# Node filter of a graph network: rows in runs of four, and the inverse root written straight into the output row

## The chip, the cores and the metric

The kernel runs on one core of a Trainium2 chip. The metric is the device time of one execution in microseconds (us). In the profile PE is TensorE's matmul, PEld its weight load, DVE is VectorE, ACT ScalarE, POOL GpSimd, and SP the engine that issues the plain DMAs.

## The reference

Four graph layers over 100,000 nodes of 128 features and 50,000 edges, sorted by target. Each layer adds to x its result on h = relu(layernorm(x)). The change concerns the second half of the second layer, the filter:

```
h    = x @ W_in2f.T + b_in2f
Wij  = ssp(f_ij @ W_f1.T + b_f1) @ W_f2.T + b_f2        # ssp(a) = softplus(a) - log 2
agg  = segment_sum(h[dst] * Wij * edge_weight, src)     # one row per node
out  = ssp(agg @ W_o1.T + b_o1) @ W_o2.T + b_o2
x    = x + out
```

A later layer needs deg_inv_sqrt = rsqrt(max(degree, 1)) of each node, with one added to the degree for the node itself. The filter's sums carry the count of edges in a further column, so the inverse root is made here and travels with the node's row.

## The kernel before, in words

The kernel is a sequence of passes, each a block of five programs (one an engine) that meet at semaphores only. The names of passes used below: the first and second pass (first layer), the edge filter, the node filter, the linear pass and the last pass. All but the node filter stay as they are.

The node filter (`filter_nodes`) goes over the 100,000 rows in 196 steps of T = 4 tiles of P = 128 rows, 512 rows a step; the last step has 160. A row of `sums` and of `out` has W = 132 numbers (528 bytes: 128 features, then column AUX = 128 for the count or the inverse root, and padding), a row of the table of x has 128 (512 bytes). Step i does this:

- SP loads the sums into `agg` and x into `x`, and at the end stores `y`, each as one DMA per step (`move`, L866). In a tile of 512 rows, row t * 128 + p goes to partition p, place t.
- TensorE turns agg (`turn`, L980); ScalarE copies that to SBUF (`copy_sums`, L942); TensorE multiplies by W_o1 (`first`, L987).
- VectorE makes z = max(a + b, 0) (`positive`, L912); ScalarE makes abs, exp and ln (`soften`, L950, L952, L954); VectorE joins both to ssp (`soften`, L919); TensorE multiplies by W_o2 (`second`, L994).
- GpSimd adds the bias to x (`add_bias`, L894).
- VectorE counts (`count`, L906: degree from column AUX of agg); ScalarE takes the logarithm (`log_degree`, L960) and exp(-0.5 ln) (`root`, L966) into a buffer `inv_root`; VectorE copies that into column AUX of `y` (L927) and adds the product and x into the rest of y (L928); both are `finish`.

`agg`, `x`, `y` and `inv_root` have 4 slots, slot i % 4 for step i; the other buffers and the PSUM banks have 2. Every engine works in rounds: in round r it does its pieces in a written order, each for step r - lag. A negative lag is ahead. The orders are

```
SP    load_sums -2, load_x 2, store 6
POOL  add_bias 0
DVE   positive 2, finish 5, count 0, soften 3
ACT   copy_sums 1, root 2, log_degree 1, soften 2
PE    second 4, first 1, turn 0
```

An engine does not pass a piece whose wait is not met. load_x(i) waits for finish(i-4), store(i) for finish(i). finish(i) waits for second(i), the bias, the root and for the store of i-4, which used the same slot of y. root(i) waits for the logarithm and, for its slot of `inv_root`, for finish(i-4). The wait for a store is a wait on the semaphore that its DMA raises when it has landed.

Of the kernel before, what the change touches and what calls it, by code (L numbers as in the profile page):

```python
# [8 lines left out]
ALU, ACT, AX = mybir.AluOpType, mybir.ActivationFunctionType, mybir.AxisListType  # L9

P = 128
N, D = 100000, 128
E, R = 50000, 20
W = D + 4
AUX = D
# [9 lines left out]
T = 4  # L25
# [29 lines left out]
def take(eng, sem, n):  # L55

    eng.wait_ge(sem, n)
    eng.nop().then_inc(sem, -n)  # L58
# [17 lines left out]
class Kernel:  # L76
# [3 lines left out]
    def sb(self, name, shape, dt=FP32):  # L80
        return self.ctx.enter_context(self.nc.sbuf_tensor(name, shape, dt))
# [727 lines left out]
def filter_nodes(k, a, name, table, sums, out):  # L809
# [5 lines left out]
    sb = k.own  # L815
    agg, x, y = sb("agg", [P, 4, T, W]), sb("x", [P, 4, T, D]), sb("y", [P, 4, T, W])
    agg_t, z, soft, ssp = (sb(n, [P, 2, T, P]) for n in ("agg_t", "z", "soft", "ssp"))
    degree, lnd, inv_root = sb("degree", [P, 2, T]), sb("lnd", [P, 2, T]), sb("inv_root", [P, 4, T])
    s_agg, s_x = [k.sem(f"{name}_agg{s}") for s in range(4)], [k.sem(f"{name}_x{s}") for s in range(4)]
    s_stored = [k.sem(f"{name}_stored{s}") for s in range(4)]  # L820
    (s_turned, s_agg_t, s_first, s_z, s_soft, s_act, s_ssp, s_second, s_biased, s_out, s_degree, s_lnd, s_root, s_pad) = (
        k.sem(f"{name}_{n}") for n in (
            "turned", "agg_t", "first", "z", "soft", "act", "ssp", "second", "biased", "out", "degree", "lnd", "root", "pad"))
    rest = N - (STEPS - 1) * T * P

    def bank(ps, s):
        return ps[:, T * (s % 2):T * (s % 2) + T, :]
# [4 lines left out]
    def known(i, least):  # L832

        return not isinstance(i, int) or i >= least
# [4 lines left out]

    def uses(i, s, slots):  # L840

        return (i - s % slots) * (16 // slots) + 16 + (16 if isinstance(i, int) and i == STEPS - 1 else 0)

    def every_round(eng, stages):

# [11 lines left out]

    def move(sp, tile, s, rows, i, sem, width, store=False):

        if isinstance(i, int) and i == STEPS - 1:  # L860
            lo = i * T * P
            parts = [(tile[:, s, 0, 0:width], rows[lo:lo + P, 0:width]), (tile[0:rest - P, s, 1, 0:width], rows[lo + P:N, 0:width])]
        else:
            parts = [(tile[:, s, :, 0:width], rows[bass.ds(i * T * P, T * P), 0:width].rearrange("(t p) w -> p t w", p=P))]
        for on_chip, dram in parts:
            sp.dma_start(*((dram, on_chip) if store else (on_chip, dram))).then_inc(sem, 16)  # L866

    with nc.Block() as block:
        @block.sync
        def _(sp):  # L870
            def load_sums(i, s):
                if known(i, 4):
                    sp.wait_ge(s_turned, i - 3)
                    sp.wait_ge(s_degree, i - 3)
                move(sp, agg, s, sums, i, s_agg[s], W)

            def load_x(i, s):
                if known(i, 4):
                    sp.wait_ge(s_out, i - 3)
                move(sp, x, s, table, i, s_x[s], D)  # L880

            def store(i, s):
                sp.wait_ge(s_out, i + 1)
                move(sp, y, s, out, i, s_stored[s], W, store=True)

            every_round(sp, ((-2, load_sums), (2, load_x), (6, store)))
            for s in range(4):
                sp.wait_ge(s_stored[s], uses(STEPS - 4 + s, s, 4))

        @block.gpsimd  # L890
        def _(pool):
            def add_bias(i, s):
                take(pool, s_x[s], 32 if isinstance(i, int) and i == STEPS - 1 else 16)
                pool.tensor_tensor(x[:, s, :, :], x[:, s, :, :], k.B["L1_gnn_b_o2"].unsqueeze(1).to_broadcast([P, T, D]), ALU.add).then_inc(s_biased, 1)  # L894
            every_round(pool, ((0, add_bias),))

        @block.vector
        def _(dve):
            v = nc.vector

            def count(i, s):
                dve.wait_ge(s_agg[s], uses(i, s, 4))
                if known(i, 2):
                    dve.wait_ge(s_lnd, i - 1)

                v.tensor_scalar(degree[:, s % 2, :], agg[:, s, :, AUX], 1.0, 1.0, ALU.add, ALU.max).then_inc(s_degree, 1)  # L906

            def positive(i, s):
                dve.wait_ge(s_first, i + 1)
                if known(i, 2):  # L910
                    dve.wait_ge(s_ssp, i - 1)
                v.tensor_scalar(flat(z[:, s % 2, :, :]), flat(bank(k.ps_b, s)), k.o1_bias[:, 0:1], 0.0, ALU.add, ALU.max).then_inc(s_z, 1)  # L912

            def soften(i, s):
                dve.wait_ge(s_act, i + 1)
                dve.wait_ge(s_z, i + 1)
                if known(i, 2):
                    dve.wait_ge(s_second, i - 1)
                v.scalar_tensor_tensor(ssp[:, s % 2, :, :], z[:, s % 2, :, :], -LOG2, soft[:, s % 2, :, :], ALU.add, ALU.add).then_inc(s_ssp, 1)  # L919

            def finish(i, s):
                dve.wait_ge(s_second, i + 1)
                dve.wait_ge(s_biased, i + 1)
                dve.wait_ge(s_root, i + 1)
                if known(i, 4):
                    dve.wait_ge(s_stored[s], uses(i - 4, s, 4))
                v.tensor_copy(y[:, s, :, AUX], inv_root[:, s, :])  # L927
                v.tensor_tensor(y[:, s, :, 0:D], bank(k.ps_c, s), x[:, s, :, :], ALU.add).then_inc(s_out, 1)  # L928

            v.memset(y[:, :, :, D:W], 0.0).then_inc(s_pad, 1)  # L930
            dve.wait_ge(s_pad, 1)
            every_round(dve, ((2, positive), (5, finish), (0, count), (3, soften)))

        @block.scalar
        def _(act):
            sc = nc.scalar

            def copy_sums(i, s):
                act.wait_ge(s_turned, i + 1)
                if known(i, 2):  # L940
                    act.wait_ge(s_first, i - 1)
                sc.activation(agg_t[:, s % 2, :, :], bank(k.ps_a, s), ACT.Copy).then_inc(s_agg_t, 1)  # L942

            def soften(i, s):
                what = flat(soft[:, s % 2, :, :])
                act.wait_ge(s_first, i + 1)
                act.wait_ge(s_z, i + 1)
                if known(i, 2):
                    act.wait_ge(s_ssp, i - 1)
                sc.activation(what, flat(bank(k.ps_b, s)), ACT.Abs, bias=k.o1_bias[:, 0:1]).then_inc(s_soft, 1)  # L950
                act.wait_ge(s_soft, 2 * i + 1)
                sc.activation(what, what, ACT.Exp, scale=-1.0).then_inc(s_soft, 1)  # L952
                act.wait_ge(s_soft, 2 * i + 2)
                sc.activation(what, what, ACT.Ln, bias=1.0).then_inc(s_act, 1)  # L954

            def log_degree(i, s):
                act.wait_ge(s_degree, i + 1)
                if known(i, 2):
                    act.wait_ge(s_root, i - 1)
                sc.activation(lnd[:, s % 2, :], degree[:, s % 2, :], ACT.Ln).then_inc(s_lnd, 1)  # L960

            def root(i, s):
                act.wait_ge(s_lnd, i + 1)
                if known(i, 4):
                    act.wait_ge(s_out, i - 3)
                sc.activation(inv_root[:, s, :], lnd[:, s % 2, :], ACT.Exp, scale=-0.5).then_inc(s_root, 1)  # L966

            sc.preload_act_table_set("natural_log_exp_and_others")
            every_round(act, ((1, copy_sums), (2, root), (1, log_degree), (2, soften)))

        @block.tensor
        def _(pe):
            t = nc.tensor

            def turn(i, s):
                pe.wait_ge(s_agg[s], uses(i, s, 4))
                if known(i, 2):
                    pe.wait_ge(s_agg_t, i - 1)
                for j in range(T):
                    last = t.transpose(bank(k.ps_a, s)[:, j, :], agg[:, s, j, 0:D], k.ident[:, :])  # L980
                last.then_inc(s_turned, 1)

            def first(i, s):
                pe.wait_ge(s_agg_t, i + 1)
                if known(i, 2):
                    pe.wait_ge(s_act, i - 1)
                t.matmul(flat(bank(k.ps_b, s)), k.W["L1_gnn_W_o1"], flat(agg_t[:, s % 2, :, :]), start=True, stop=True).then_inc(s_first, 1)  # L987

            def second(i, s):
                pe.wait_ge(s_ssp, i + 1)  # L990
                if known(i, 2):
                    pe.wait_ge(s_out, i - 1)
                for j in range(T):
                    last = t.matmul(bank(k.ps_c, s)[:, j, :], ssp[:, s % 2, j, :], k.W["L1_gnn_W_o2"], start=True, stop=True)  # L994
                last.then_inc(s_second, 1)
            every_round(pe, ((4, second), (1, first), (0, turn)))
# [1048 lines left out]
```

## Time and profile before

| | |
|---|---|
| median of 3 runs | 4840.45 us (4839.67 to 4844.76) |
| the profiled execution | 4842.99 us, its span 4841.2 us |
| busy, share of the span | PE 87%, DVE 81%, ACT 63%, POOL 67% |
| granted TensorE clock, mean | 0.887 |
| the node filter, first to last z | 2998.4 to 3524.2 us of the span |

The profile is one execution. Its span runs from the first to the last instruction. The node filter is a ninth of it; shares over the span say little of it, so the rows below are taken from that stage.

### The profile page before, as it was taken

What the parts mean: (1) busy time and instruction counts of PE and PEld (TensorE: products, weight loads), DVE (VectorE), ACT (ScalarE), POOL (GpSimd) and SP (SyncE); (2) the same over time, 40 slices, a digit from 0 to 9 for tenths busy, and PEclk for the clock granted to TensorE, in tenths of its full rate; (3) what the DMA queues carried; (4) which work ended last, traced back from release to release, by engine and by line L of the source; (5) the groups of instructions that cost most, each with busy time, mean ns of one, the idle gap of its engine ahead of it and who ended that gap; (6) DMA issues with size and microseconds to landing.
All of it is one profiled execution on the core that took longest, in us unless ns stands there. A gap on an engine that the chain in (4) does not pass through costs nothing. (4 is left out here: it accounts for less than half of the span.)

```text
span 4841.2 us, 125232 instructions
## 1 busy us (share of the span) xinstructions
PE 4195.8 (87%) x28688; PEld 3616.5 (75%) x28689; DVE 3929.2 (81%) x13164; ACT 3067.3 (63%) x8460; POOL 3232.8 (67%) x3407
## 2 busy tenths in 40 slices
PE   1899999899999777777777775999969999969998
PEld 1899999799999755666656663666658888858886
DVE  4899999466666588888888884999969999958887
ACT  0899999444444355555555553999955555558886
POOL 1777776466666278888888884444478888657774
PEclk7899999899999877666677666999979999989999
DMA  1677777688888544444444444999958888879997
GB/s 57 196 245 245 245 245 240 172 246 242 243 243 243 151 66 65 64 64 63 65 65 64 64 65 85 299 299 299 298 123 197 196 196 196 191 178 250 249 249 192
DMA packets 1472493, 865.87 MB, mean 179 GB/s; under 512 B 136140, under 2 KB 1415919, under 8 KB 1472343
## 3 DMA queue, kind: packets, MB, share of 16 engines
q1 hardware_dynamic: 1353175, 707.52, 52.9%
q0 software_dynamic: 119168, 156.70, 19.2%
q8 instruction: 52, 0.85, 0.1%
q14 instruction: 98, 0.80, 0.1%
HBM read 525.25 MB, written 338.63 MB: 178 GB/s over the span
## 5 line engine op out<-in xcount | busy, mean ns | idle before, releaser
L1245 DVE TENSOR_TENSOR select<-lane,place 128x1024 f32<-128x1024 f32 x784 | 955.1, 1219 | 22.6 <-PEq L118 14.8
L614 POOL DMA_INDIRECT sums<-summed,sidx x392 | 633.2, 1615 | 147.9 <-issue 117.0
L1539 POOL DMA_INDIRECT stage<-table,src_col x392 | 435.8, 1112 | 300.5 <-PE ps_a L1609 198.7
L1318 POOL DMA_INDIRECT stage<-x,src_col x392 | 445.2, 1136 | 278.0 <-issue 140.3
L1693 POOL DMA_INDIRECT stage<-table,src_col x392 | 496.0, 1265 | 100.6 <-issue 82.6
L606 POOL DMA_INDIRECT rows<-table,dst_col x392 | 398.8, 1017 | 200.8 <-issue 115.8
L729 ACT ACTIVATE h<-rows,shift,rstd 128x128 f32<-128x128 f32 x392 | 171.8, 485 | 548.4 <-DVE shift L646 548.4
L1901 POOL DMA_INDIRECT stage<-table,src_col x392 | 406.6, 1037 | 130.8 <-issue 129.0
L1477 PE MATMUL ps_c<-ring,select 128*128 x3136 | 479.1, 275 | 0.0
L1631 PE MATMUL ps_c<-ring,select 128*128 x3136 | 478.2, 275 | 0.0
L1854 PEld LDWEIGHTS ps_c<-ring,select 128*128 128x128 f32 x3136 | 382.0, 192 | 95.2 <-issue 95.2
L1965 PEld LDWEIGHTS ps_c<-ring,select 128*128 128x128 f32 x3136 | 382.3, 192 | 94.3 <-issue 94.3
L894 POOL TENSOR_TENSOR x<-x,bias 128x512 f32<-128x512 f32 x196 | 257.4, 1313 | 290.2 <-POOLq L58 290.2
L774 PE MATMUL ps_a<-ident,h 128*128 128x128 f32 x392 | 148.3, 387 | 323.9 <-ACT h L729 322.8
L1477 PEld LDWEIGHTS ps_c<-ring,select 128*128 128x128 f32 x3136 | 414.1, 192 | 0.0
L1631 PEld LDWEIGHTS ps_c<-ring,select 128*128 128x128 f32 x3136 | 413.2, 192 | 0.0
L1587 ACT ACTIVATE ring<-ps_sum,share_col 128x128 f32 (+1 forms) x392 | 122.9, 364 | 413.3 <-PE ps_sum L1617 413.3
L1854 PE MATMUL ps_c<-ring,select 128*128 x3136 | 382.9, 275 | 0.4 <-DVE select L1245 0.4
L1965 PE MATMUL ps_c<-ring,select 128*128 x3136 | 383.0, 275 | 0.0
L1562 DVE TENSOR_TENSOR y<-ps_c,res 128x512 f32<-128x512 f32 x196 | 135.6, 692 | 285.5 <-PE ps_c L1631 285.5
L803 PE MATMUL ps_sum<-msg,same 128*128 128x132 f32 x1568 | 349.3, 396 | 17.4 <-DVE msg L694 16.7
L803 PEld LDWEIGHTS ps_sum<-msg,same 128*128 128x128 f32 x1568 | 325.4, 302 | 33.7 <-DVE msg L694 18.1
(237 smaller groups left out, 11990.1 us busy)
## 6 DMA issues: line engine op xcount, KB each, us to landing
table<-y SPq DMA_DIRECT2D x390, 264.0 KB, 5.3
node_x<-table SPq DMA_DIRECT2D x390, 264.0 KB, 4.0
table<-y SPq DMA_DIRECT2D x390, 256.0 KB, 2.7
sums<-zeros SPq DMA_DIRECT2D x195, 264.0 KB
agg<-sums SPq DMA_DIRECT2D x195, 264.0 KB, 5.2
node_x<-x SPq DMA_DIRECT2D x195, 256.0 KB, 3.0
node_x<-table SPq DMA_DIRECT2D x195, 256.0 KB, 3.5
res<-x SPq DMA_DIRECT2D x195, 256.0 KB, 3.1
```

The costliest lines, as they stand in the source:

```text
L606: pool.indirect_dma_start(out=rows[:, s, q, :], out_offset=None, in_=table, in_offset=bass.IndirectOffsetOnAxis(ap=k.dst_col[:, i * 2 + q: ...
L614: pool.indirect_dma_start(out=sums, out_offset=bass.IndirectOffsetOnAxis(ap=sidx[:, s, q:q + 1], axis=0), in_=summed[:, s, q, :], in_offse ...
L803: last = t.matmul(k.ps_sum[:, s % 2, q * W:(q + 1) * W], same[:, s % 2, c, q * P:(q + 1) * P], msg[:, s % 2, c, :], start=(c == 0), stop=( ...
L1245: return v.tensor_tensor(select[:, slot, :, :], k.lane[:, :].unsqueeze(1).to_broadcast([P, T * B, P]), k.place[:, bass.ds(i * T * B, T * B ...
L1318: pool.indirect_dma_start(out=stage[:, s, q, :], out_offset=None, in_=table, in_offset=bass.IndirectOffsetOnAxis(ap=k.src_col[:, e * B + q ...
L1477: last = t.matmul(where[:, j, :], select[:, s % 4, j * B + q, :], ring[:, bass.ds(places[j * B + q], D)], start=False, stop=(q == B - 1))
L1539: pool.indirect_dma_start(out=stage[:, s, q, :], out_offset=None, in_=table, in_offset=bass.IndirectOffsetOnAxis(ap=k.src_col[:, e * B + q ...
L1631: last = t.matmul(where[:, j, :], select[:, s % 4, j * B + q, :], ring[:, bass.ds(places[j * B + q], D)], start=False, stop=(q == B - 1))
L1693: pool.indirect_dma_start(out=stage[:, s, q, :], out_offset=None, in_=table, in_offset=bass.IndirectOffsetOnAxis(ap=k.src_col[:, e * B + q ...
L1854: last = t.matmul(where[:, j, :], select[:, s % 4, j * B + q, :], ring[:, bass.ds(places[j * B + q], D)], start=False, stop=(q == B - 1 an ...
L1901: pool.indirect_dma_start(out=stage[:, s, q, :], out_offset=None, in_=table, in_offset=bass.IndirectOffsetOnAxis(ap=k.src_col[:, e * B + q ...
L1965: last = t.matmul(where[:, j, :], select[:, s % 4, j * B + q, :], ring[:, bass.ds(places[j * B + q], D)], start=False, stop=(q == B - 1 an ...
```

## The change

Each partition now moves four rows that follow one another in memory: row 4 p + t of a step goes to partition p, place t, so one run is 2,112 bytes (sums, out) or 2,048 (x). The last step, with 160 rows, becomes one DMA over 40 partitions. The buffer `inv_root` and the copy by VectorE are dropped: ScalarE's root writes column AUX of y itself. For that, root waits until the padding of y is set (s_pad, once) and until the store of i-4 has landed, and the store waits for root too. finish keeps its wait for the store of i-4 and loses the one for root.

```diff
-    degree, lnd, inv_root = sb("degree", [P, 2, T]), sb("lnd", [P, 2, T]), sb("inv_root", [P, 4, T])
+    degree, lnd = sb("degree", [P, 2, T]), sb("lnd", [P, 2, T])
...
-        return (i - s % slots) * (16 // slots) + 16 + (16 if isinstance(i, int) and i == STEPS - 1 else 0)
+        return (i - s % slots) * (16 // slots) + 16
...
     def move(sp, tile, s, rows, i, sem, width, store=False):
-        if isinstance(i, int) and i == STEPS - 1:
-            lo = i * T * P
-            parts = [(tile[:, s, 0, 0:width], rows[lo:lo + P, 0:width]), (tile[0:rest - P, s, 1, 0:width], rows[lo + P:N, 0:width])]
-        else:
-            parts = [(tile[:, s, :, 0:width], rows[bass.ds(i * T * P, T * P), 0:width].rearrange("(t p) w -> p t w", p=P))]
-        for on_chip, dram in parts:
-            sp.dma_start(*((dram, on_chip) if store else (on_chip, dram))).then_inc(sem, 16)
+        n = rest if isinstance(i, int) and i == STEPS - 1 else T * P
+        on_chip = tile[0:n // T, s, :, 0:width]
+        dram = rows[bass.ds(i * T * P, n), 0:width].rearrange("(p t) w -> p t w", t=T)
+        sp.dma_start(*((dram, on_chip) if store else (on_chip, dram))).then_inc(sem, 16)
...
             def store(i, s):
                 sp.wait_ge(s_out, i + 1)
+                sp.wait_ge(s_root, i + 1)
                 move(sp, y, s, out, i, s_stored[s], W, store=True)
...
             def finish(i, s):
                 dve.wait_ge(s_second, i + 1)
                 dve.wait_ge(s_biased, i + 1)
-                dve.wait_ge(s_root, i + 1)
                 if known(i, 4):
                     dve.wait_ge(s_stored[s], uses(i - 4, s, 4))
-                v.tensor_copy(y[:, s, :, AUX], inv_root[:, s, :])
                 v.tensor_tensor(y[:, s, :, 0:D], bank(k.ps_c, s), x[:, s, :, :], ALU.add).then_inc(s_out, 1)
...
             def root(i, s):
                 act.wait_ge(s_lnd, i + 1)
+                act.wait_ge(s_pad, 1)
                 if known(i, 4):
-                    act.wait_ge(s_out, i - 3)
-                sc.activation(inv_root[:, s, :], lnd[:, s % 2, :], ACT.Exp, scale=-0.5).then_inc(s_root, 1)
+                    act.wait_ge(s_stored[s], uses(i - 4, s, 4))
+                sc.activation(y[:, s, :, AUX], lnd[:, s % 2, :], ACT.Exp, scale=-0.5).then_inc(s_root, 1)
```

## Rows read from the trace of the kernel before

**Rows 1.** Windows, node and edge filter: engines' busy us; TensorE clock, DMA share, GB/s

```profile
3100.00:3200.00 100.00, 92.80 (x524) 63.91 (x523) 96.74 (x189) 95.57 (x224) 48.33 (x38) 1.00 1.17 299
2000.00:2100.00 100.00, 77.84 (x337) 62.19 (x336) 81.77 (x371) 51.94 (x153) 81.41 (x62) 0.65 0.45 65
```

**Rows 2.** Single lines: ns min/median/max, first and last start, forms

```profile
L912 DVE TENSOR_SCALAR z<-ps_b,o_bias x196: 749/751/752, 2998.4 to 3524.2; 128x512 f32<-128x512 f32 x196
L927 DVE COPY y<-inv_root x196: 158/614/1267, 3009.4 to 3531.0; 128x4 f32<-128x4 f32 x196
L906 DVE TENSOR_SCALAR degree<-agg x196: 151/153/1005, 2994.5 to 3521.0; 128x4 f32<-128x4 f32 x196
L919 DVE SCALAR_TENSOR_TENSOR ssp<-z,soft x196: 675/678/1777, 3002.7 to 3528.6; 128x512 f32<-128x512 f32 x196
```

**Rows 3.** Timeline, node filter, steady stretch: start us, us, engine, line

```profile
3301.31 0.68 DVE L928 TENSOR_TENSOR y<-ps_c,x 128x512 f32<-128x512 f32 x1
...
3302.71 1.28 POOL L894 TENSOR_TENSOR x<-x,bias 128x512 f32<-128x512 f32 x1 [1.34 <-POOLq L58]
...
3303.22 0.20 ACT L966 ACTIVATE inv_root<-lnd 128x4 f32<-128x4 f32 x1
...
3303.43 0.58 DVE L927 COPY y<-inv_root 128x4 f32<-128x4 f32 x1
...
3303.71 0.55 SPq L866 DMA_DIRECT2D table<-y  x1
...
3305.92 1.27 POOL L894 TENSOR_TENSOR x<-x,bias 128x512 f32<-128x512 f32 x1 [1.93 <-POOLq L58]
3305.98 1.24 DVE L927 COPY y<-inv_root 128x4 f32<-128x4 f32 x1
```

**Rows 4.** Timeline, node filter, just after its fill

```profile
3009.50 0.68 DVE L928 TENSOR_TENSOR y<-ps_c,x 128x512 f32<-128x512 f32 x1
...
3010.21 0.37 SPq L866 DMA_DIRECT2D x<-table  x1
...
3010.63 0.51 SPq L866 DMA_DIRECT2D table<-y  x1
...
3011.80 0.58 ACT L942 ACTIVATE agg_t<-ps_a 128x512 f32<-128x512 f32 x1
...
3012.28 0.20 ACT L966 ACTIVATE inv_root<-lnd 128x4 f32<-128x4 f32 x1
...
3012.43 1.13 PE L987 MATMUL ps_b<-agg_t,wt 128*128 128x512 f32 x2
...
3013.60 0.75 DVE L912 TENSOR_SCALAR z<-ps_b,o_bias 128x512 f32<-128x512 f32 x1 [0.31 <-PE ps_b L987]
...
3014.26 1.03 DVE L927 COPY y<-inv_root 128x4 f32<-128x4 f32 x1
3014.38 0.58 ACT L942 ACTIVATE agg_t<-ps_a 128x512 f32<-128x512 f32 x1
3014.86 0.19 ACT L966 ACTIVATE inv_root<-lnd 128x4 f32<-128x4 f32 x1
```

**Rows 5.** DMA issues, node filter, steady: count, KB each, median us to landing

```profile
table<-y SPq DMA_DIRECT2D x149, 264.0 KB, 5.3
```

**Rows 6.** DMA issues, node filter, its tail

```profile
table<-y SPq DMA_DIRECT2D x4, 264.0 KB, 2.8
```

**Rows 7.** DMA issues: stores of the first, second and linear pass, in this order

```profile
table<-y SPq DMA_DIRECT2D x26, 256.0 KB, 3.3
...
table<-y SPq DMA_DIRECT2D x53, 256.0 KB, 2.5
...
table<-y SPq DMA_DIRECT2D x73, 264.0 KB, 4.8
```

**Rows 8.** DMA issues, node filter, its fill: the first store

```profile
table<-y SPq DMA_DIRECT2D x1, 264.0 KB, 4.8
```

**Rows 9.** The page: GB/s in 40 slices of the span

```profile
GB/s 57 196 245 245 245 245 240 172 246 242 243 243 243 151 66 65 64 64 63 65 65 64 64 65 85 299 299 299 298 123 197 196 196 196 191 178 250 249 249 192
```

More of the change, by code:

```diff
@@ L824, in filter_nodes @@
     rest = N - (STEPS - 1) * T * P
+    assert rest % T == 0
     def bank(ps, s):
@@ L892, in add_bias @@
             def add_bias(i, s):
-                take(pool, s_x[s], 32 if isinstance(i, int) and i == STEPS - 1 else 16)
+                take(pool, s_x[s], 16)
                 pool.tensor_tensor(x[:, s, :, :], x[:, s, :, :], k.B["L1_gnn_b_o2"].unsqueeze(1).to_broadcast([P, T, D]), ALU.add).then_inc(s_biased, 1)
```

## The prediction

> **What bounds the kernel now.** I read the windows view first, for a steady stretch of the stage that the change touches: VectorE is busy 97 us of 100, ScalarE 96, TensorE 93 at a granted clock of 1.00, and the DMA engines carry 299 GB/s at a share above 1 [rows 1]. From the first to the last z there are 3524.2 - 2998.4 = 525.8 us for 195 rounds, 2.696 us a round [rows 2]; what lies outside this stage keeps its time. So no engine has much to give, and the question is which one has its time for a bad reason.
>
> The views of single lines answer that for VectorE. The copy of the inverse root into y moves 128x4 elements and takes 614 ns at the median, though 158 at the least; the count, of the same size, takes 153 [rows 2]. The timeline shows why: the copy that starts at 3303.43 ends at 3304.01, and GpSimd's bias add ends at 3303.99; the next starts at 3305.98 and ends at 3307.22, the add at 3307.19 [rows 3]. Whenever it starts, the copy ends with GpSimd's add. The Trainium skill, page "SBUF — State Buffer", section "Who interferes with whom", has it that a copy from SBUF to SBUF can lock a port pair that GpSimd shares, and that whoever comes second waits out the other's whole instruction; the trace agrees with it, within 0.03 us.
>
> Then the chain of one round of ScalarE without a stall. From one root to the next, with no idle time on ScalarE, it takes 14.86 - 12.28 = 2.58 us (of times from 3000 us on) [rows 4]: the floor of a round, whatever VectorE is spared.
>
> **The change part by part.** *The copy goes.* VectorE was held there by GpSimd for 614 - 158 = 456 ns in a median round [rows 2]. z, ssp, y and the count by themselves are 0.75 + 0.68 + 0.68 + 0.15 = 2.26 us [rows 2, 4], so the next limit is ScalarE's 2.58. With nothing added, the gain would be (2.696 - 2.58) x 195 = 23 us. The stall may move on to the count or to ssp, which come next on VectorE: their longest took 1.005 and 1.777 us, 0.85 and 1.1 over their medians [rows 2]. The time that VectorE then has over covers it: some 0.8 us in a round of 3.05, as comes out below. So I cost it at nothing; without that cover it would be 0.3 us where it falls.
>
> *The three transfers get runs of 2,112 or 2,048 bytes* instead of 528 or 512, with the same bytes. Today a store lands 5.3 us after its issue, beside 2.8 us in the tail of the same stage, where the stores run almost alone [rows 5, 6]. Nobody waits for that now, so a shorter landing alone gains nothing: the loads are issued rounds ahead and finish waits for the store of four steps earlier.
>
> *The wait moves.* This is the part that decides. root writes into y now, so it must wait until store(i-4), the last user of that slot, has landed. finish had that wait at lag 5; root has it at lag 2. finish(i) runs in VectorE's round i+5, the store is issued behind it, and root(i+4) runs in ScalarE's round i+6. In the trace, y at 3301.31 ends at 3301.99 and its store is issued at 3303.71; ScalarE's next root, at 3303.22, is the one four steps on [rows 3], and it ran before that store was even issued. Landing 5.3 us later, at 3309.0, it would have come 5.8 us late. Behind root stand, on ScalarE, the logarithm, the three activations of soften and the next copy_sums; for these wait VectorE's ssp, TensorE's second and first, and so the next z and the next finish. It is a closed loop, so a round becomes as long as the loop allows. Over three rounds, with each piece at its unstalled time [rows 4]:
>
> - root(i+1) to copy_sums(i+3), the first piece of ScalarE's next round: 14.38 - 12.28 = 2.10.
> - copy_sums(i+3) through TensorE's first to z(i+3): 13.60 - 11.80 = 1.80. finish(i) stands behind z(i+3) in VectorE's order.
> - z to the instruction after it, 14.26 - 13.60 = 0.66; y itself 0.68, from 9.50 to 10.18; from there to the issue of the x load, which stands ahead of the store on SP's queue, 10.21 - 10.18 = 0.03; and to the store's issue 10.63 - 10.21 = 0.42.
> - ScalarE's waking, and the second wait that the store and the root now have: the trace shows no such step alone; below, 0; above, 0.1, since y's end to SP's issue is 0.03. I take 0.06.
> - the landing L of the store, and then root(i+4).
>
> The sum is 5.75 + L for three rounds, so a round is (5.75 + L) / 3, and not under 2.58. Equal to today's 2.696 is L = 2.34. At most 2.0 would hide the wait wholly.
>
> *What L will be* is the one unknown, as no store of 2,112-byte runs here has a measured landing. Below: 2.5 us for 256 KB in the second pass, and 2.8 in this stage's tail [rows 6, 7]. Above: today's 5.3 [rows 5]; 4.8 for the stage's first store, in the fill, right behind an x load [rows 8]; and 4.8 in the linear pass [rows 7]. In between: 3.3 in the first pass [rows 7], where SP also issues a load of 256 KB just ahead of each store, at about 245 GB/s [rows 9]. The case is nearest to that row: a store behind a 256 KB load, and 264 + 256 + 264 = 784 KB a round, 803,000 bytes, which in 3.05 us is 263 GB/s. Fewer packets speak for less, the short gap and the 4.8 of the fill for more. I take 3.4. Then a round is 9.15 / 3 = 3.05 us.
>
> The Trainium skill, page "DMA: Bandwidth & Descriptors", section "Anatomy of one DMA", speaks against the change: a DMA's semaphore can't fire before its last byte is confirmed, and HBM is the slowest target. By its fit of about 2.0 us and bytes over 436 GB/s, given there for the other kind of queue, a store would land in 2.6 us (an estimate), a round would be 2.79 and the kernel some 18 us slower; the tail's 2.8 is near it, the steady 5.3 is not.
>
> *The rest* costs nothing that counts: the last step's two transfers become one, three issues fewer at the end, under 1 us at 0.4 to 0.5 each [rows 4], if they counted at all; VectorE loses one wait. root writes four elements a partition as before.
>
> *The sum.* (3.05 - 2.696) x 195 = 69 us more. The profiled execution took 4842.99 us, with a span of 4841.2 and 1.8 us around it; it stands 2.5 us above the median of 4840.45. So 4842.99 + 69 = 4912 in the profile's terms, and 4909 against the median.
>
> **The rivals.**
>
> *The wait is hidden and the freed VectorE decides (the other side).* Place: root's wait. Point: L under 2.34, and the whole gain at 2.0 or less. For it: the copy's stall is real [rows 2, 3], and longer runs mean fewer of them. Against: no full store in the rows lands under 2.5 us [rows 5 to 8]. It would give 2.58 a round, 23 us less, 4818. The lock rule of the Trainium skill, named above, would by itself send the time this way, since it gives VectorE its stall back.
>
> *The store doesn't queue behind the x load.* L = 2.3 to 2.7, as in the second pass and the tail. A round of 2.68 to 2.82, from -3 to +24 us, 4838 to 4864: no change, or just slower.
>
> *The landing stays what it is.* L = 4.6 to 5.3: 3.45 to 3.68 a round, +147 to +192 us, 4987 to 5032. For it: fill and linear pass [rows 7, 8]. Against: rounds of 3 us ask for less traffic than the DMA engines carry now, so what stands in front of a store should shrink.
>
> *TensorE's clock falls as well.* It is busy 92.8% of 2.696, 2.5 us a round; of 3.05 that is 82%. The clock is 1.00 at 93% busy, and 0.65 in the stretch of the edge filter where TensorE was busy 78% [rows 1]. At 0.65 the two matmuls of first, 1.13 us of the loop [rows 4], would take 1.74, 0.2 us more a round, 39 us on top: 4948.
>
> **How the numbers follow.** About 0.2% (10 us) is what a measurement can tell from no change. The chances: the loop with L from 2.7 to 4.4 (with or without part of the clock's fall) 0.64; not queued 0.16, of which 0.09 falls within 10 us and 0.07 above; landing stays long or the clock falls wholly 0.14; hidden 0.06. So faster 0.06, same 0.09, slower 0.85. I predict 4909. The likeliest case alone spans 2.82 to 3.38 a round, 4864 to 4974. The range goes from 4842, which leaves out the hidden case and part of the no-change one, to 4985, which leaves out most of the long landings: together just under 0.2.
>
> **What the changed kernel's profile would show.** No copy on VectorE, and GpSimd's add no longer stretching it: right for the first step. ScalarE idle before the root, released by the store's DMA, 0.3 to 0.6 us a round, and busy 83 to 90% of the stage: the loop. z to z at about 3.05 us. Landing of the store 3 to 4 us, and packets of the stage a quarter of today's. Wrong would be: no idle time before the root and ScalarE near 100% (the wait is hidden), a landing under 2.4 us, a granted clock well below 1.00 with matmuls of first above 1.1 us, or idle time on VectorE at the count or at ssp that GpSimd's add ends.

## The result, and the profile after

The changed kernel takes 4974.7 us at the median (4966.0 to 4976.8), the kernel before 4840.1 in the same comparison: a ratio of 1.0274, with a 95% interval of 1.0257 to 1.029. It is slower by 134.6 us. The forecast was slower, 4909, in a range of 4842 to 4985: the direction and the range hold, but the loss is twice the one that I worked out (135 against 69).

First the windows view of the changed kernel, two steady stretches of the node filter, with the columns of [rows 1].

```profile
3100.00:3200.00 100.00, 73.97 (x420) 51.95 (x418) 67.71 (x120) 77.79 (x176) 40.16 (x29) 1.00 0.80 235
3300.00:3400.00 100.00, 73.70 (x420) 51.87 (x418) 68.19 (x119) 78.37 (x179) 39.92 (x30) 1.00 0.80 238
```

Every engine lost work per time against [rows 1]: VectorE went from 97 to 68 us of 100, ScalarE from 96 to 78, TensorE from 93 to 74, and the DMA engines from 299 to 236 GB/s. Nothing is full any more. Something that none of these rows counts as work sets the round, so the next view is who waits for whom, from 3100 to 3600 us (us in total, times, longest).

```profile
PE ps_b L985 <- ACT agg_t L939: 133.0, 140, 2.0
PEld ps_b L985 <- ACT agg_t L939: 124.6, 110, 2.2
DVE z L911 <- PE ps_b L985: 108.8, 127, 1.1
ACT y L964 <- DMA table<-y: 99.3, 127, 1.7
```

Read from the bottom: ScalarE's root (L964) waits for the DMA of the store, 99 us in all, in 127 of 148 rounds; TensorE's first (L985) waits for ScalarE's copy_sums, and VectorE's z for TensorE. In the kernel before, no engine waited for a store in this stage. The round has gone from 400 / 149 = 2.68 to 500 / 148 = 3.38 us.

The single lines and the landings, to be set beside [rows 2] and [rows 5]:

```profile
L911 DVE TENSOR_SCALAR z<-ps_b,o_bias x196: 750/751/752, 3001.0 to 3658.0; 128x512 f32<-128x512 f32 x196
L905 DVE TENSOR_SCALAR degree<-agg x196: 157/160/1266, 2997.1 to 3653.0; 128x4 f32<-128x4 f32 x196
L918 DVE SCALAR_TENSOR_TENSOR ssp<-z,soft x196: 677/692/1805, 3005.3 to 3661.1; 128x512 f32<-128x512 f32 x196
```

```profile
agg<-sums SPq DMA_DIRECT2D x148, 264.0 KB, 4.4
table<-y SPq DMA_DIRECT2D x147, 264.0 KB, 3.8
x<-table SPq DMA_DIRECT2D x148, 256.0 KB, 3.6
```

First to last z now takes 657.0 us instead of 525.8, 131 us of the 135. The store lands after 3.8 us instead of 5.3; and yet it is late.

One turn of the loop, from the timeline (start us, us):

```profile
3300.12 0.21 ACT L964 ACTIVATE y<-lnd 128x4 f32<-128x4 f32 x1 [0.80 <-DMA table<-y]
...
3302.22 0.58 ACT L939 ACTIVATE agg_t<-ps_a 128x512 f32<-128x512 f32 x1
3302.32 1.26 POOL L893 TENSOR_TENSOR x<-x,bias 128x512 f32<-128x512 f32 x1 [1.56 <-POOLq L58]
3302.35 1.78 DVE L918 SCALAR_TENSOR_TENSOR ssp<-z,soft 128x512 f32<-128x512 f32 x1 [0.39 <-ACT soft L951]
...
3304.17 0.75 DVE L911 TENSOR_SCALAR z<-ps_b,o_bias 128x512 f32<-128x512 f32 x1
...
3304.83 0.68 DVE L925 TENSOR_TENSOR y<-ps_c,x 128x512 f32<-128x512 f32 x1
...
3305.70 0.33 SPq L864 DMA_DIRECT2D x<-table  x1
...
3306.29 0.36 SPq L864 DMA_DIRECT2D table<-y  x1
...
3309.79 0.21 ACT L964 ACTIVATE y<-lnd 128x4 f32<-128x4 f32 x1 [1.12 <-DMA table<-y]
```

Root at 3300.12, the next copy_sums 2.10 later, z 1.95 after that, y 0.66 after z, y's end at 3305.51, the x load 0.19 later, the store another 0.59, and root, three rounds on, 3.50 after the store's issue: 9.67 us. Over the 146 such turns between 3100 and 3600 us the means are 2.14 + 1.865 + 0.667 + 0.68 + 0.188 + 0.588 + 4.03 = 10.16 us, and a third of that is 3.39 us, the round. The sum gives the size of each piece, but by itself it does not prove the loop: from a root to the third next root it is three rounds in any steady kernel. What points to the loop is that root sits idle until the store has landed; the run with root later, below, is the proof.

### The profile page after: what moved, and what is told of

Read it like the earlier page. It is cut to its first block and busy times, and to the rows that moved or that the text cites. A ratio compares the mean times of both kernels' runs of the same rounds, so it can differ in the third digit from the quotient of the medians.

```text
span 4974.8 us, 125221 instructions
## 1 busy us (share of the span) xinstructions
PE 4195.6 (84%) x28688; PEld 3622.0 (73%) x28689; DVE 3872.4 (78%) x12968; ACT 3083.4 (62%) x8460; POOL 3246.2 (65%) x3407
## 5 line engine op out<-in xcount | busy, mean ns | idle before, releaser
L893 POOL TENSOR_TENSOR x<-x,bias 128x512 f32<-128x512 f32 x196 | 268.7, 1371 | 408.0 <-POOLq L58 408.0
L985 PE MATMUL ps_b<-agg_t,wt 128*128 128x512 f32 x392 | 222.2, 649 | 172.8 <-ACT agg_t L939 171.6
```

## The experiments

My theory was that the wait of root for the landed store, and its place in the rounds, costs all of it. The rivals: the longer runs are themselves slower (the rate did fall from 299 to 237 GB/s), or GpSimd's hold on VectorE has only moved. All times are compared with the kernel before on the same chip; its median there was 4836 to 4839 us.

**The runs of four rows alone.** `inv_root`, the copy and finish's waits as before, only `move` and its counts changed:

```diff
+        dram = rows[bass.ds(i * T * P, n), 0:width].rearrange("(p t) w -> p t w", t=T)
...
                 v.tensor_copy(y[:, s, :, AUX], inv_root[:, s, :])
```

> The runs of four rows alone; inv_root, VectorE's copy and finish's waits stay as before. My theory (the new wait of root for a landed store costs all 135 us): this kernel has no such wait, so 4830 to 4845 us, a round of 2.65 to 2.70, the copy still ending with GpSimd's add, landing of a store under 4.5 us and no engine waiting for it. Rival (the runs themselves are slower, since the DMA engines carry 237 GB/s after the change and 299 before it): near 4975, a round of 3.3 to 3.4, with loads that engines wait for.

4865.2 us, ratio 1.0057 (1.004 to 1.0073): neither. The rival is out, as 135 us are not there, but my expectation missed too: long runs alone lose 26 us. The groups by line of this kernel, 3100 to 3500 us (busy us, mean ns, idle before):

```profile
L924 DVE COPY y<-inv_root 128x4 f32<-128x4 f32 x141 | 100.7, 714 | 0.0
...
L903 DVE TENSOR_SCALAR degree<-agg 128x4 f32<-128x4 f32 x141 | 37.2, 264 | 0.0
```

A store lands after 3.6 us, an x load after 3.4 instead of 5.3, no engine but GpSimd waits for them (it waits before each of its adds, as before), and VectorE is 97% busy. The copy is now held for longer (714 ns on average, and the count 264; the same view of the kernel before has 645 and 178). I come back to it below.

**The whole change with root later.** One thing moved, with four slots of `lnd` for it:

```diff
-            every_round(act, ((1, copy_sums), (2, root), (1, log_degree), (2, soften)))
+            every_round(act, ((1, copy_sums), (4, root), (1, log_degree), (2, soften)))
```

> The whole change, with one thing moved: root at lag 4 instead of 2 in ScalarE's rounds, and four slots of the logarithm for it. The wait for the landed store stays in the code. My theory: the loop then runs over five rounds and asks for (6.1 + 4.0) / 5 = 2.0 us, below ScalarE's floor of 2.58, so the wait never stands: a round of 2.58 to 2.65, 4817 to 4832 us, faster than the kernel before. Rival one (the runs, or ScalarE's write into y, cost the time): near 4975. Rival two (GpSimd's hold on VectorE moves to the count and ssp): a round of 2.65 to 2.75, 4832 to 4852, with VectorE busy above 95% and ssp at 0.9 us on average.

4818.5 us, ratio 0.9963 (0.9949 to 0.9978): faster than the kernel before, by 18 us, and some 150 us faster than the change with root at lag 2 (by the two ratios). Its windows row:

```profile
3100.00:3500.00 400.00, 382.46 (x2166) 268.06 (x2165) 371.98 (x618) 389.58 (x927) 200.25 (x155) 1.00 0.95 310
```

155 rounds in 400 us are 2.58 us each, the floor of ScalarE that [rows 4] gave, with ScalarE busy 97.4%. The wait for the store is still in the code, the store lands after 4.2 us, later than in the slow kernel, and nobody waits for it. So neither the write into y nor the runs cost the 135 us; the place of the wait does.

**The change without a wait for the store in root.** Long runs as in the change, no copy, root writes `inv_root`, which nothing reads. Against the kernel before, `move` and its counts aside, these lines go:

```diff
-                dve.wait_ge(s_root, i + 1)
...
-                v.tensor_copy(y[:, s, :, AUX], inv_root[:, s, :])
```

> The runs of four rows, and neither the copy nor a write of the root into y: root writes inv_root as before and nothing reads it, so the column of the inverse root is left out. My theory: the change without its wait, 2.58 to 2.65 us a round, 4817 to 4832 us. Rival (the runs are slower): near 4975. If GpSimd's hold moves on to the count and ssp: 4832 to 4852.

4817.5 us, ratio 0.996 (0.9945 to 0.9974), 2.58 us a round. It agrees with the kernel above to 1 us.

**The same with short runs.** `move` as before, only the copy and its wait left out:

```diff
-                dve.wait_ge(s_root, i + 1)
...
-                v.tensor_copy(y[:, s, :, AUX], inv_root[:, s, :])
```

> The rows as before in runs of 512 and 528 bytes, without the copy: the column of the inverse root is left out. It parts VectorE's stall from the DMA engines. If the copy's stall sets the round: 2.58 to 2.65 us, 4817 to 4832 us. If the DMA engines at 299 GB/s, with their landing of 5.3 us, set it as well: 2.65 to 2.70, 4832 to 4842, with GpSimd's add waiting for x and finish waiting for the add.

4838.1 us, ratio 1.0002 (0.9993 to 1.0012): no change. The stall is still there, on the next instruction:

```profile
L919 DVE SCALAR_TENSOR_TENSOR ssp<-z,soft 128x512 f32<-128x512 f32 x149 | 104.4, 700 | 0.0
L906 DVE TENSOR_SCALAR degree<-agg 128x4 f32<-128x4 f32 x149 | 104.2, 699 | 0.0
```

The count went from 178 to 699 ns on average, taking over what the copy lost. Waits of finish for the add are 0.7 us in all, so what I expected to see of the DMA engines did not show in this kernel.

**Root alone, with short runs.** The other half of the change: the copy and its wait go, the store waits for root, and root itself becomes

```diff
+                act.wait_ge(s_pad, 1)
                 if known(i, 4):
-                    act.wait_ge(s_out, i - 3)
+                    act.wait_ge(s_stored[s], uses(i - 4, s, 4))
+                sc.activation(y[:, s, :, AUX], lnd[:, s % 2, :], ACT.Exp, scale=-0.5).then_inc(s_root, 1)
```

> The other half of the change alone: root writes into y and waits for the landed store, the rows stay in runs of 512 and 528 bytes. By the loop as measured in the changed kernel (6.1 us and the landing, over three rounds), with a landing between 4.4 and 5.3 us for short runs: 3.5 to 3.8 us a round, 4995 to 5055 us, slower than the whole change; the longer runs then made the loop shorter. Rival (the loop's landing does not depend on the runs): 3.3 to 3.45 a round, 4960 to 4985.

5002.9 us, ratio 1.0347 (1.0325 to 1.0369). ScalarE's root waits for the store, which lands after 4.4 us instead of 3.8:

```profile
table<-y SPq DMA_DIRECT2D x113, 264.0 KB, 4.4
```

114 rounds in 400 us are 3.51 us. So the long runs gave some 30 us back to a change that loses 167 without them.

**The store ahead of the x load on SP.**

```diff
-            every_round(sp, ((-2, load_sums), (2, load_x), (6, store)))
+            every_round(sp, ((-2, load_sums), (6, store), (2, load_x)))
```

> The whole change, but SP issues the store ahead of the x load in each round. It takes the issue of the load, 0.59 us, out of the loop, and the load's bytes from in front of the store. If the store queues behind the load: a landing of 2.8 to 3.2 us, a loop of 5.5 + 3.0 to 3.4, 2.85 to 2.97 a round, 4870 to 4895 us. If it does not queue (the landing stays at 3.8): (5.5 + 4.0) / 3 = 3.2, 4935 to 4945 us. If the wait were not the cause: 4975.

4880.0 us, ratio 1.0089 (1.007 to 1.0108); the store lands after 3.1 us:

```profile
table<-y SPq DMA_DIRECT2D x138, 264.0 KB, 3.1
```

So the load that is issued 0.59 us ahead costs the store some 0.7 us of landing. In the timeline the same pieces are 5.51 + 3.21 = 8.72 us over three rounds, 2.90 us each: 95 us come back, from two pieces: 0.59 of issue, and 0.82 of landing and waking (4.03 to 3.21); a third of 1.41 over 195 rounds is 92.

**GpSimd's add cut to 8 of 128 columns,** in the changed kernel and in the kernel before:

```diff
-                pool.tensor_tensor(x[:, s, :, :], x[:, s, :, :], k.B["L1_gnn_b_o2"].unsqueeze(1).to_broadcast([P, T, D]), ALU.add)
+                pool.tensor_tensor(x[:, s, :, 0:8], x[:, s, :, 0:8], k.B["L1_gnn_b_o2"][:, 0:8].unsqueeze(1).to_broadcast([P, T, 8]), ALU.add)
```

> The whole change, with GpSimd's bias add cut to 8 of 128 columns, so that it hardly holds VectorE; the bias of the other columns is left out. If GpSimd's hold on the count and ssp stretches the loop: 0.1 to 0.2 us off a round, 4935 to 4960 us. If the loop covers it: 4970 to 4977.

4959.6 us, ratio 1.0244 (1.0221 to 1.0267), against 1.0274 (1.0257 to 1.029) for the change: some 10 to 15 us less, with intervals that overlap; from first to last z it is 647.8 us instead of 657.0. It lies at the slow end of what I expected, and not for the reason that I expected. ssp is at 690 ns on average instead of 870, and is never held. But from 3100 to 3600 us the loop goes from 10.16 to 9.95 us, and of these 0.21 us only 0.03 lie between copy_sums and z, where a held ssp delays z (1.866 to 1.836); 0.18 lie between the store's issue and root (4.03 to 3.855), as the store lands after 3.6 us instead of 3.8. So the hold in front of z costs about 0.03 / 3 x 195 = 2 us. Why the store lands earlier with a smaller add, no run shows.

> The kernel before with the same cut of the add (the bias of 120 columns is left out). If the copy's stall alone sets the round before the change: copy at 0.16 us, 2.58 to 2.62 a round, 4817 to 4828 us. If the DMA engines with short runs set it as well, at about 300 GB/s and 803,000 bytes a round: 2.65 to 2.69, 4830 to 4842 us, with the landing still above 5 us.

4831.5 us, ratio 0.9985 (0.9976 to 0.9995): some 7 us less, no more. With the add out of the way the copy takes 170 ns, and now the DMA engines show:

```profile
PEld ps_a L980 <- DMA agg<-sums: 54.4, 98, 1.2
...
DVE y L927 <- DMA table<-y: 19.1, 70, 0.5
...
DVE degree L906 <- DMA agg<-sums: 14.0, 37, 0.8
```

149 rounds in 400 us, as before, at 299 GB/s. So in the kernel before two things held the same round: GpSimd's hold, and behind it the transfers with short runs.

**Root at lag 4 with short runs, and long runs alone with the small add.** The first has the edit of root as above, with the moved lag, and `move` as before:

```diff
-                v.tensor_copy(y[:, s, :, AUX], inv_root[:, s, :])
...
-            every_round(act, ((1, copy_sums), (2, root), (1, log_degree), (2, soften)))
+            every_round(act, ((1, copy_sums), (4, root), (1, log_degree), (2, soften)))
```

> The rows as before in runs of 512 and 528 bytes, the copy gone, root writing into y at lag 4 instead of 2. If short runs hold a round at 2.68 us through the DMA engines, as the kernel without the copy and the one with the small add point to: 4828 to 4842 us, landing above 5 us, 298 GB/s. If only the place of the wait counts: 4815 to 4822, as with long runs.

4833.6 us, ratio 0.9992 (0.9982 to 1.0002): no change that can be told, 300 GB/s, landing 5.2 us. Root waits for a store only 11 times, 4 us in all. Taking the copy away is worth nothing while the runs are short.

What holds such a round shows on SP. From 3100 to 3500 us SP waits for no semaphore in any of the four kernels of 2.68 us a round (before, without the copy, before with the small add, and this one): it issues one DMA behind the other, and each issue takes long. The x load's issue in this kernel, and in the changed kernel with long runs (ns min/median/max):

```profile
L866 SPq DMA_DIRECT2D x<-table x197: 347/708/1471, 2997.4 to 3521.4; - x197
L864 SPq DMA_DIRECT2D x<-table x196: 312/333/472, 2998.6 to 3656.3; - x196
```

Short runs alone are not enough for that: in the kernel with root alone, at 3.51 us a round, the same issue takes 373 ns at the median. With long runs SP has time over even at 2.58 us a round: with root at lag 4 it waits 100 us of 400 for VectorE and TensorE.

The second has long runs, the copy and root as before, and the small add:

```diff
+        dram = rows[bass.ds(i * T * P, n), 0:width].rearrange("(p t) w -> p t w", t=T)
...
+                pool.tensor_tensor(x[:, s, :, 0:8], x[:, s, :, 0:8], k.B["L1_gnn_b_o2"][:, 0:8].unsqueeze(1).to_broadcast([P, T, 8]), ALU.add)
```

> Long runs alone, which came out at 4865 us, with GpSimd's add cut to 8 of 128 columns (the bias of the others is left out); copy and waits as before. If GpSimd's add, started earlier by the shorter landing, holds VectorE's copy and count and so makes a round of 2.84 us: 2.58 to 2.63 a round without it, 4815 to 4828 us. If long runs cost something else: 4855 to 4870.

4817.7 us, ratio 0.9957 (0.9943 to 0.9971), 2.58 us a round, with the copy at 166 ns. So long runs alone are slower only because GpSimd's add holds VectorE's copy and count. Its line of the copy (busy us, mean ns, idle before):

```profile
L924 DVE COPY y<-inv_root 128x4 f32<-128x4 f32 x156 | 25.9, 166 | 0.0
```

Why the hold comes out longer there I can only argue. Add and copy are themselves a loop: y's end, the next x load, its landing, the add, the end of the held copy, y. With 3.4 us of landing and the pieces of that kernel it is 0.19 + 3.4 + 1.30 + 0.68 = 5.57 us, two rounds of about 2.8; with the 0.70 and 5.3 us of the kernel before it would be 7.98 us, three rounds of 2.66, though SP does not wait for y there. No run varied the landing alone to show it.

The best version is the change with root at lag 4: 4818.5 us.

## Why the prediction was right in direction and half in size

- *The wait makes a loop, and the loop is the round.* Shown. Root's idle time ends with the store's DMA, and the same wait two rounds later costs nothing: with it there, the whole change is 18 us faster than the kernel before (4818.5 us).
- *The size of the loop.* Mis-sized in three terms, 9.15 put and 10.16 us measured; a third of the difference over 195 rounds is the missing 66 us. With that the time came out just past the far end of the likeliest case (4864 to 4974), though the landing was inside its bounds: 0.44 us of the 1.01 lie in pieces for which the prediction gave no bounds.
  - *The landing with ScalarE's waking*: 3.4 + 0.06 put, 4.03 measured (median landing 3.8): 0.57 us, the largest. I took the first pass as nearest, at 3.3 [rows 7]; a store 0.59 us behind a load in this stage lands later than that, and after 3.1 us without the load in front.
  - *From y's end to the store's issue*: 0.45 put, 0.78 measured, 0.33 us. My rows [rows 4] were from just after the fill, where the rounds are written out one by one. In the loop that repeats, SP takes 0.19 us from y's end to the load and 0.59 to the store, where the written-out rounds of the changed kernel show 0.03 and 0.42:

```profile
3010.48 0.68 DVE L925 TENSOR_TENSOR y<-ps_c,x 128x512 f32<-128x512 f32 x1
...
3011.19 0.33 SPq L864 DMA_DIRECT2D x<-table  x1
...
3011.61 0.38 SPq L864 DMA_DIRECT2D table<-y  x1
```

  - *The pieces in between*: 0.11 us more. GpSimd's hold is 0.03 of it, below.
- *The copy's stall moves on, at no cost.* Nearly so. It did move on: ssp is at 0.87 us on average, the count at up to 1.27. The cover that I gave, VectorE's time over, held for all but 0.03 us of the loop, about 2 us of the kernel: z and y stand in the loop behind ssp. Cutting the add gives more back, 10 to 15 us, but by an earlier landing of the store, which I had not thought of and whose cause stays open. In the kernel with root at lag 4 the cover is whole: the count takes 0.5 us and the round is at ScalarE's floor.
- *Without the wait, 2.58 us a round by ScalarE, 23 us less.* Half right. The round is right for the whole change without its wait (2.58 us; 18 and 19 us less by the ratios), but for another reason than I gave. I put the gain down to the copy. Without long runs the copy is worth nothing (4838.1, 4833.6 us), since the transfers, with SP's long issues, hold 2.68 us by themselves. And I put long runs down as no gain by themselves: right, they even lose 26 us, but only through GpSimd's hold.
- *No queueing behind the x load; the landing stays long.* Both out: 3.8 us with the load ahead, 3.1 without, against 5.3 before. Longer rounds and longer runs both went with an earlier landing: with short runs 5.3 us at 2.68 us a round and 4.4 at 3.51, with long runs 4.2 at 2.58 and 3.8 at 3.38.
- *TensorE's clock falls.* Out: it was granted 1.00 from 3050 us to the stage's end, and first took 1.12 us against 1.13 before.
- *The lock and the warning.* Copy, count and the two-input ssp are held (up to 1.27 and 1.81 us), z and y never are (z 750 to 752 ns, y 678 to 692 in the changed kernel). The lock of the Trainium skill, page "SBUF — State Buffer", section "Who interferes with whom", fits this: z and y have at most one input in SBUF. The rival that built on the lock failed: the wait was not hidden, and taking the copy away by itself gave nothing (4838.1 us). The Trainium skill, page "DMA: Bandwidth & Descriptors", section "Anatomy of one DMA", was the right warning about waiting for a store; by its fit the estimate was 2.6 us, and the measured 3.8 us, and 3.1 with the store ahead of the load, are above it.

## What to carry to other kernels

Where a write takes over a buffer, look up which round the landing of its last user's store falls into, and add up the loop: the work in order from the waiting instruction to the store that a later wait of the same kind needs, and that store's landing, divided by the rounds that all this spans. Such a wait belongs as late in the rounds as its reader allows; here two rounds were worth some 150 us. Take the pieces of the loop from the part of the trace that repeats, not from its written-out beginning. And a busy engine may be one that is held: before a stall is taken away, look at what holds the same round behind it.

## What the hardware showed that I had not expected

- Runs of 528 and 512 bytes stayed at 298 to 300 GB/s in four kernels of 2.68 us a round, with a DMA share of 1.13 to 1.17 and landings of 5.2 to 5.3 us. Runs of 2,112 and 2,048 bytes carried 310 GB/s at a share of 0.95 to 0.96 in three kernels of 2.58 us a round, and landed after 4.0 to 4.5 us there.
- TensorE kept its upper clock (1.00) with 74 us busy of 100 in this stage, while the edge filter of the same profile was granted 0.68 with 76:

```profile
2000.00:2100.00 100.00, 76.00 (x338) 60.51 (x336) 81.92 (x373) 51.42 (x153) 81.11 (x63) 0.68 0.45 64
```

- An instruction on VectorE that is held by GpSimd counts as busy in the profile: 97% of VectorE before the change held about a sixth of a round of such time (0.46 us of 2.68).
